# x 5 to x 7 loaded whole instead of in two halves, each once both of its places in the ring are stored

### Which function is being tuned?

```python
def _L0_cond_ref(x, A, B, adapter_ids):              # x: 8 x 512 x 2048 float32
    Bx = jnp.einsum('bni,bri->bnr', x, B[adapter_ids])       # rank 16
    return jnp.einsum('bnr,bor->bno', Bx, A[adapter_ids])

def _L0_ffn_ref(x, W_org, lora_down, lora_up, lora_keys, Wq):
    base = jnp.einsum('bsi,oi->bso', x, W_org)
    q = jnp.einsum('bi,ki->bk', x.mean(axis=1), Wq)
    scores = jnp.einsum('bk,ek->be', q, lora_keys) / math.sqrt(K)
    coeffs = jax.nn.softmax(scores, axis=-1)
    h = jnp.einsum('bsi,eir->bser', x, lora_down)
    delta = jnp.einsum('be,bser,ero->bso', coeffs, h, lora_up)
    return base + delta

x = x + _L0_ffn_ref(_L0_cond_ref(x, A, B, itok_B_3_7), W_org, lora_down, lora_up, lora_keys, Wq)
```

### Which lines change?

A load of x 5, x 6 or x 7 is one transfer of 4 MB in rows of 32 KB, issued once both halves that held its places are stored; TensorE waits for the whole batch ahead of quarter 0 of its `bx`. x 4, whose places are the last and the first of the ring, stays in halves.

```diff
             def load_x(b, h):
                 n = b * XH + h
                 if n >= HALVES:
-                    sp.wait_ge(stored[n % HALVES], 16 * PIECES[(n - HALVES) // XH])
-                sp.dma_start(chunks(b, h * HC, HC), half_in_dram(x, b, h)).then_inc(x_in[n % HALVES], 16)
+                    sp.wait_ge(stored[n - HALVES], 16)
+                sp.dma_start(chunks(b, h * HC, HC), half_in_dram(x, b, h)).then_inc(x_in[h], 16)
 
             def load_whole_x(b):
+                if b > WHOLE:
+                    for n in (b * XH - HALVES, b * XH + 1 - HALVES):
+                        sp.wait_ge(stored[n], 16)
                 sp.dma_start(chunks(b, 0, C), x[b, :, :, :].rearrange("p c t -> p (c t)")).then_inc(x_whole[b], 16)
...
             load_whole_x(3)
-            for n in range(HALVES, NB * XH):
-                load_x(n // XH, n % XH)
+            load_x(WHOLE, 1)
+            for b in range(WHOLE + 1, NB):
+                load_whole_x(b)
...
-                if b < WHOLE:
+                if b != WHOLE:
                     if q == 0:
                         pe.wait_ge(x_whole[b], 16)
                 elif q % HQ == 0:
-                    pe.wait_ge(x_in[(b * XH + q // HQ) % HALVES], 16)
+                    pe.wait_ge(x_in[q // HQ], 16)
```

More of the change, by code:

```diff
@@ L99, in lora_ffn @@
         w_in = [sem(f"w_in{n}") for n in range(len(W_PARTS))]
-        x_whole = [sem(f"x_whole{i}") for i in range(WHOLE)]
-        x_in = [sem(f"x_in{i}") for i in range(HALVES)]
+        x_whole = [sem(f"x_whole{b}") for b in range(NB)]
+        x_in = [sem(f"x_in{h}") for h in range(XH)]
         stored = [sem(f"stored{i}") for i in range(HALVES)]
```

### What does the profiler show before the change?

How to read it: one execution, slowest core, us unless ns; L and a number is a source line. 1 busy time by engine, 2 the same in 40 slices (tenths; PEclk the granted TensorE clock), 3 DMA queues, 4 the chain that set the end, 5 groups by cost and what they waited for, 6 DMA issues and landing times.

```text
span 227.8 us, 2480 instructions
## 1 busy us (share of the span) xinstructions
PE 206.0 (90%) x1088; PEld 74.7 (33%) x1088; DVE 84.9 (37%) x106; ACT 24.8 (11%) x62; POOL 3.0 (1%) x12
## 2 busy tenths in 40 slices
PE   7499999999999999999999999999999998988600
PEld 3155556444334333323233232322322212213100
DVE  2000001000000100128759486694856915836900
ACT  2000011000001000123021130201312100210000
POOL 0000040000000000000000000000000000000000
PEclk9769999999999999999999999999999769999555
DMA  6999999999999999999999999999999999999995
GB/s 249 426 428 428 430 447 452 426 403 460 437 397 429 466 391 434 463 391 457 403 426 434 417 434 427 426 434 426 426 443 413 429 440 426 432 426 429 437 426 227
DMA packets 5914, 95.65 MB, mean 420 GB/s; under 512 B 656, under 2 KB 656, under 8 KB 656
## 3 DMA queue, kind: packets, MB, share of 16 engines
q1 hardware_dynamic: 3600, 61.95, 63.9%
q10 hardware_dynamic: 2304, 33.56, 34.5%
HBM read 61.95 MB, written 33.55 MB: 419 GB/s over the span
## 4 chain that ended last, share of the span: by engine, by line
PE 65%; DMA 20%; DVE 9%; ACT 1%; issue 0%; SPq 0%
PE y_ps L222 25%; PE bx_ps L261 9%; DMA out_y<-xs 9%; PE y_ps L307 9%; PE m_ps L292 9%; DVE xs L467 8%; DMA xs<-in_x 7%; PE y_ps L214 7%; DMA xs<-in_w_gq 4%; PE m_ps L283 2%; PE y_ps L215 2%; PE bx_ps L268 1%; PE y_ps L243 1%; ACT m_sb L417 1%; PE y_ps L234 0%
## 5 line engine op out<-in xcount | busy, mean ns | idle before, releaser
L467 DVE TENSOR_TENSOR xs<-y_ps,xs 128x1024 f32<-128x1024 f32 x64 | 75.0, 1219 | 37.5 <-PE y_ps L307 37.3
L222 PE MATMUL y_ps<-xs,head_sb 128*128 128x512 f32 x128 | 57.5, 598 | 0.0
L307 PE MATMUL y_ps<-xr,m_sb 16*128 16x512 f32 x256 | 45.5, 665 | 2.4 <-ACT m_sb L417 1.4
L222 PEld LDWEIGHTS y_ps<-xs,head_sb 128*128 128x128 f32 x128 | 23.5, 190 | 30.9 <-issue 30.9
L261 PE MATMUL bx_ps<-xs,b_sb 128*32 128x512 f32 x256 | 31.9, 598 | 0.5 <-DMA xs<-in_x 0.5
L292 PE MATMUL m_ps<-up_sb,g_scaled 128*16 128x512 f32 x256 | 31.6, 627 | 0.2 <-DVE g_scaled L457 0.2
L307 PEld LDWEIGHTS y_ps<-xr,m_sb 16*128 16x128 f32 x256 | 14.7, 188 | 27.5 <-DVE xs L467 13.5
L214 PE MATMUL y_ps<-xs,head_sb 128*128 128x512 f32 x32 | 19.2, 685 | 3.2 <-DMA xs<-in_w_gq 3.2
L447 DVE TENSOR_REDUCE neg_max<-m_ps 128x1 f32<-128x8 f32 x8 | 1.3, 159 | 40.5 <-PE m_ps L274 40.5
L292 PEld LDWEIGHTS m_ps<-up_sb,g_scaled 128*16 128x16 f32 x256 | 7.3, 101 | 23.6 <-issue 22.4
L261 PEld LDWEIGHTS bx_ps<-xs,b_sb 128*32 128x32 f32 x256 | 6.7, 109 | 22.4 <-issue 21.0
(11 more groups left out here) (34 smaller groups left out, 41.6 us busy)
## 6 DMA issues: line engine op xcount, KB each, us to landing
out_y<-xs ACTq DMA_DIRECT2D x16, 2048.0 KB, 19.7
xs<-in_x SPq DMA_DIRECT2D x4, 4096.0 KB, 23.2
xs<-in_x SPq DMA_DIRECT2D x8, 2048.0 KB, 17.1
xs<-in_w_main SPq DMA_DIRECT2D x4, 2048.0 KB, 25.3
xs<-in_w_main SPq DMA_DIRECT2D x2, 4096.0 KB, 18.5
xs<-in_w_gq SPq DMA_DIRECT2D x4, 1280.0 KB, 12.0
up_sb<-in_up SPq DMA_DIRECT2D x1, 4096.0 KB, 28.6
head_sb<-in_head SPq DMA_DIRECT2D x1, 1104.5 KB, 5.3
```

What stands on the lines that cost most here:

```text
L222: mm = nc.tensor.matmul(y_ps[:, j * S:(j + 1) * S], a_sb[:, n, :], w_ring[:, at, j * S:(j + 1) * S], start=(n == 0), stop=(n == C - 1))
L307: mm = nc.tensor.matmul(y_ps[:, bank * S:(bank + 1) * S], m_sb[rows, b % 2, i * P:(i + 1) * P], xr[rows, b % 2, :], start=True, stop=True)
L467: nc.vector.tensor_tensor(at, y_ps[:, pair:pair + 2 * S], at, ALU.add).then_inc(y_added, 1)
```

### How fast was the old version?

| what | value |
|---|---|
| time, median of 3 | 229.69 us (229.26 to 229.75) |
| the profiled execution: its own time, its span | 229.6 us, 227.8 us |
| TensorE busy | 206.0 us (90%); 10.00 of each 10 us from 100 to 170 us |
| VectorE busy | 84.9 us (37%) |
| DMA | 95.65 MB, mean 420 GB/s; 426 to 431 GB/s from 120 to 170 us |
| loads of x, issue to landing, median | 23.2 us for 4 MB, 17.1 us for 2 MB |
| stores, 16 of 2 MB, issue to landing | shortest 10.9, median 19.7, longest 30.0 us; the last is issued at 215.9 us |

### What did the forecast say?

From 100 to 170 us TensorE and the DMA engines (about 430 GB/s) were both taken as limits. Waits of +11.5 us, 4 back at the last store and a little less for longer rows gave about +6.5: 236.0 us, range 231.0 to 240.0.

### Did it help?

Change in run time: +3.7%.

The changed kernel takes 238.02 us (median of 5 runs, 237.59 to 238.69), the kernel before 229.75 us on the same chip. The ratio is 1.0369, 95% interval 1.0357 to 1.0382: slower by 8.3 us. The profiled execution took 237.59 us, its span is 235.8 us, 8.0 more than before. Some executions take a slower state, over 1.5% above the fastest of their kernel, and are left out of the times here: one of the kernel before (236.17 us), one with only the joint wait (238.25), one with only the rows back to 16 KB (242.24), and two of the four with the quarters needed later (235.10 and 236.54).

A forecast was written before the change was run, and what follows sets the result against it.

The forecast's parts named there:

- Loads arrive with no slack: From 100 to 170 us: the second half of x 6 lands at 172.3 us, when TensorE is just ready for it.
- Part comes back, about 4: At the kernel's end: the last store needs about 7 us with the queue drained, instead of 10.9; -4 us.
- the last term: Loads of x 5 and x 6: longer rows may win over half the DMA rate; +11.5 - 4 becomes about +6.5 us.
- The rival that the stores would run so far ahead: Whole loads take 12 us, x 5 lands at 146, x 6 at 163; end at 229.7 us; within 0.2%: chance 0.06.

### Why was the prediction right in its path and short by 2 us?

The forecast was 236.0 us in a range of 231 to 240; 238.02 was measured. The main cause of the slowdown: TensorE, busy throughout in this stretch, must have the whole of x 6 before quarter 0 of its `bx`, where half was enough. The whole of x 6 is there at 175.35 us, and the quarter started at 163.01 before: 12.3 us. With this joint wait alone, loads issued as early as before, quarter 0 of x 6 stood until 172.74 us (9.7 of the 12.3) and the kernel took 235.8 us; with the later issue alone 231.8; with x 6 alone put back to halves, its first one issued early again, 232.4; with the first two quarters of x 5 and x 6 moved behind the landing about 231.4, in two executions.

- "Loads arrive with no slack": right. Before, the second half of x 6 already held TensorE for 0.55 us at 172.31.
- The forecast put the issues of x 5 and x 6 at 134 and 152 us, the landings at 155.5 and 175. Measured: 134.58 and 154.28, 153.41 and 175.35. That the landing of x 6 came out within 0.4 us is luck: its load left later than forecast and began later, and then its rows moved faster (below). x 7 left at 175.09, where the forecast had 171, and was in time.
- The forecast had TensorE wait 6.5 us for x 5 and 5.5 us for x 6, which add to 12.0, and went on with 11.5, without giving a reason. Measured: 3.03 and 4.81. Still the shift came out near the forecast (12.34 at quarter 0 of x 6, 12.6 at the issue of the last but one store), since the landing of x 6 sets it, however TensorE spends the time until then. TensorE came 1.35 us late into this stretch, from a wait for x 2 at 105 us, and another term was missing in the sum. Behind the first wait the granted clock stood at 0.50 (1.2 GHz, the lower of the two levels) from 155 to 160 us, and from quarter 0 of x 5 to TensorE's arrival at that of x 6 17.1 us passed (153.41 to 170.54) instead of 14.0. x 6 hung on a store that ScalarE had issued at 136.32, before either wait, so those 3.1 us should only have shortened the second wait; no run separates them. The Trainium skill, "TensorE: Matmul & The Clock Gate", section "What's actually happening", describes this as a gate that is throttled by default and that activity opens; the trace agrees, with 0.50 behind the 3.03 us hole. Behind x 6 the lower clock counts, about 2.8 us, but the kernel before lost about as much by its own later stretch at 0.50 (180 to 185 us).
- "Part comes back, about 4": right, 4.6. The last but one store was issued 12.6 us later, the span ended 8.0 later. In the changed kernel and in each of six variants of the two kernels the span ends 11.7 to 11.8 us behind that issue; in the kernel before it is 16.4, since there the DMA engines still have a queue to work off. So the first 4.6 us of a delay there are free. That is why the late issue alone (6.9 us at the last but one store) costs only 2.0 us and the joint wait alone (8.8 us) 4.2 in its profiled execution, the lowest of its times, and 6.1 in the median. The two do not simply add: 6.9 and 8.8 us alone, 12.6 together.
- The step that failed is the last term, "and a little less, since loads in longer rows may win more than half", worth 1 us and taken off a landing of x 6 at 175. The rows did win: counted row by row in the trace, x 5 and x 6 moved at 273 and 260 GB/s, where the forecast had 215. But the forecast let x 6 follow x 5 in the queue without a gap, and there was one. The stores beside long rows end later, and x 6 waits for a store: it ended at 154.28 beside 32 KB rows and at 150.77 beside 16 KB rows, where the forecast had put 152. The first row of x 6 moved 4.3 us after its issue, where the forecast had 2 us, and so no load moved from 152.3 to 158.6 us. What the transfer gained, the gap lost again: x 6 was there at 175.35. (With x 5 to x 7 in 16 KB rows, issued as late, x 6 was there at 178.04 and the kernel took 239.7 us, so the long rows did help, but not below 175.) Without this term the forecast's own sum is 237.2. The remaining 0.8 us is the shift, 12.6 for 11.5, less what came back, 4.6 for 4, and 0.3 us between the profiled executions (8.0 apart) and the medians (8.3).
- The rival that the stores would run so far ahead that whole loads have the engines to themselves: it did not come. x 5 and x 6 took 18.8 and 21.1 us from issue to use, not 12; store rows moved beside each of them throughout.

The Trainium skill, "DMA: Bandwidth & Descriptors", section "Rules for kernel authors", advises to issue a DMA early and to wait on its semaphore late. Both halves of this are seen: waiting earlier alone cost 6.1 us, issuing later alone 2.0.

### What carries over to other kernels?

Where transfers keep the DMA engines full, merging two loads into one moves the same bytes, and the consumer's first use moves from the landing of the first half to that of the second: here 163.0 to 175.4 us. What the longer rows gained was less (x 6 there at 175.4 instead of 178.0). Before loads are merged, look in the timeline at which part of the tile is used first, and when its buffer comes free. And take the slack at the end off the sum: find the last transfer's landing with a queue ahead of it and without one.

### What did the runs show of the hardware?

- Row length sets the share between two queues that compete. In the changed kernel the 128 rows of x 5, 32 KB each, moved beside 143 store rows of 16 KB, those of x 6 beside 154; in the kernel before, 128 load rows of 16 KB moved beside 136 to 139 store rows (halves of x 5 and x 6). So in the same time the two queues move about as many rows each, and the one with the longer rows gets more: 260 to 273 GB/s for the loads, against 202 to 205 before. In time: beside the same stores x 5 was there 18.8 to 20.9 us after its issue in 32 KB rows (three kernels in which TensorE waited for it), and 24.2 and 25.6 us after the first half's issue in two transfers of 16 KB rows. Among the kernels that issue x 5 near 134 us, the store that releases x 6 ended at 149.8 and 150.8 us beside x 5 in 16 KB rows, at 153.9 to 155.0 beside x 5 in 32 KB rows. The Trainium skill, "DMA: Bandwidth & Descriptors", section "Queues, rings and completion order", says that an engine alternates between its queues packet by packet; the row counts above fit this, though they do not show how many rows an engine moves in one turn. The profile counts each row as one packet: 3600 packets on the load queue before, 3168 after, 432 fewer, which is 384 rows (3 x 128) and 48 of under 512 B.
